# Layer 0 gathers and stores, layer 1 weight scaling and the attention normaliser issued at other points

### What does this kernel compute?

```python
# layer 0
xn = layernorm(x)
x = x + selective_scan_block(xn) + shared_expert(xn) + top2_of_8_experts(xn)
# layer 1
xn = layernorm(x)
q, k, v = split(xn @ Wqkv + bqkv)                      # 16 heads of 16
probs = softmax(q @ k.T / sqrt(16) + alibi, axis=-1)   # not causal
x = x + (probs @ v) @ Wout + bout + capacity_experts(xn)
```

### Which lines change?

Five things are placed elsewhere.

1. Layer 0 scan: the row table is completed ahead of the last output group, its conversion to row numbers stands ahead of VectorE's last two adds, and the first two row gathers are issued inside this phase.
2. Routed experts to shared expert: the wait for the last two row stores leaves the SP program and stands in front of the shared expert's gathers.
3. Shared expert: the gate and up weights come in two pieces each (128 columns, then 384) with a semaphore for each piece, in place of four pieces behind one count.
4. Layer 1: the scaling of the query weights, with its wait for four loads, moves from ahead of the tile loop to behind tile 16.
5. Attention: the sums lie on 128x384 in place of 96x512 and are inverted in eight pieces, between the maxima of pairs 25 and 26; the inverse rows are read back one pair later each, and only once the maxima of the next pair have landed.

```diff
@@ scan phase, GpSimd
+            pool.wait_ge(token_ready, 1)
+            for s in range(XN):
+                pool.wait_ge(xn_stored[s], stored(NT // XN - 1))
+            for s in range(2):
+                weights["start"]["gather"](pool, s, s)
@@ scan phase, TensorE
                 out(g)
-                place(g - 1)
-            place(GROUPS - 1)
-            nc.tensor.matmul(ps_table, const["ones"], zeros[:], start=False, stop=True).then_inc(table_done, 1)
+                if g < GROUPS - 1:
+                    place(g - 1)
+                if g == GROUPS - 2:
+                    place(GROUPS - 2)
+                    place(GROUPS - 1)
+                    nc.tensor.matmul(ps_table, const["ones"], zeros[:], start=False, stop=True).then_inc(table_done, 1)
@@ scan phase, VectorE
-            dve.wait_ge(table_done, 1)
-            step(V.tensor_copy(T[:, 0:2 * NB], ps_table))
-            step(V.scalar_tensor_tensor(route["token"][:, 0:NB], table[:, 1, :], float(P), table[:, 0, :], ALU.mult, ALU.add))
+                if g == NC // W - 3:
+                    dve.wait_ge(table_done, 1)
+                    step(V.tensor_copy(T[:, 0:2 * NB], ps_table))
+                    step(V.scalar_tensor_tensor(route["token"][:, 0:NB], table[:, 1, :], float(P), table[:, 0, :], ALU.mult, ALU.add))
+                    dve.sem_inc(token_ready, 1)
@@ shared expert, SyncE
-            for i in range(IC):
-                for name, sem in (("g", loaded[0]), ("u", loaded[1])):
-                    sp.dma_start(raw[name][:, :, columns(i)], w[name][:, :, columns(i)]).then_inc(sem, 16)
+            for n, cols in enumerate((slice(0, P), slice(P, I0))):
+                for name in ("g", "u"):
+                    sp.dma_start(raw[name][:, :, cols], w[name][:, :, cols]).then_inc(loaded[name][n], 16)
@@ shared expert, GpSimd
+            for sem, count in rows_stored:
+                pool.wait_ge(sem, count)
             by_twos(pool, GROUPS, gather)
@@ shared expert, ScalarE
-                    act.wait_ge(sem, 16 * IC)
+                    if i < 2:
+                        act.wait_ge(loaded[name][i], 16)
@@ routed experts, SyncE
-            sp.wait_ge(y_stored[0], stored(BLOCKS0 // 2))
-            sp.wait_ge(y_stored[1], stored(BLOCKS0 // 2 - 1))
@@ layer 1, VectorE
-            dve.wait_ge(loaded, 16 * 4)
-            V.tensor_tensor(wqk[:, :, 0:D], wqk[:, :, 0:D], spread(q_unit_row[:], 1, [P, HC, D]), ALU.mult).then_inc(scaled, 1)
...
                 keep_logits(i, i % XN, i // XN)
+                if i == NT // 2:
+                    dve.wait_ge(loaded, 16 * 4)
+                    V.tensor_tensor(wqk[:, :, 0:D], wqk[:, :, 0:D], spread(q_unit_row[:], 1, [P, HC, D]), ALU.mult).then_inc(scaled, 1)
+                    V.tensor_scalar(bqk[:, 0:HC], bqk[:, 0:HC], q_unit[:, 0:1], None, ALU.mult).then_inc(scaled, 1)
@@ attention, SyncE
-                if s == 1:
-                    sp.wait_ge(inverse_ready, 1)
-                    sp.dma_start(r_dram[0:EARLY * HEADS, :].rearrange("h (a t) -> (h a) t", t=512), inverse[:]).then_inc(inverse_stored, 16)
                 if s == 2:
+                    sp.wait_ge(inverse_ready, PIECES)
+                    sp.dma_start(all_rows(r_dram), inverse[:]).then_inc(inverse_stored, 16)
+                if s == 3:
                     sp.wait_ge(inverse_stored, 16)
+                    sp.wait_ge(max_loaded[(s + 1) % 2], (p + 1) // 2 * MAX_LOADS + MAX_LOADS)
                     load_inverse(0)
-                if s == 3:
-                    load_inverse(1)
...
                 maxima(p + 1, s + 1)
-                if s == 0:
-                    load_inverse(2)
+                if s < 2:
+                    sp.wait_ge(max_loaded[(s + 1) % 2], (p + 1) // 2 * MAX_LOADS + MAX_LOADS)
+                    load_inverse(s + 1)
@@ attention, VectorE
+            def invert(n):
+                if n == 0:
+                    dve.wait_ge(sums_loaded, 16)
+                cols = slice(n * EACH // PIECES, (n + 1) * EACH // PIECES)
+                V.reciprocal(inverse[:, cols], sums[:, cols]).then_inc(inverse_ready, 1)
...
                 for kb in range(1, QT):
                     maxima(p, s, kb, more)
+                    if isinstance(p, int) and p - EARLY * 8 in (1, 2) and kb >= QT // 2:
+                        invert((p - EARLY * 8 - 1) * QT // 2 + kb - QT // 2)
...
-                if p == EARLY * 8 + 1:
-                    dve.wait_ge(sums_loaded, 16)
-                    V.reciprocal(inverse[:], sums[:]).then_inc(inverse_ready, 1)
```

More of the change, by code:

```diff
@@ L231, in norm_route_and_scan @@
         dest = m.sb(f"dest0", [P, NC])
-        keep = m.sb(f"keep0", [P, NC])
         row_i = m.sb(f"row_i0", [P, NC], I32)
@@ L245, in norm_route_and_scan @@
         first_tables, rest_tables = m.sem("first_tables_loaded"), m.sem("rest_tables_loaded")
-        totals_read, early_used = m.sem("totals_read"), m.sem("early_tiles_used")
+        totals_read, early_used, token_ready = m.sem("totals_read"), m.sem("early_tiles_used"), m.sem("token_ready0")
         wz = m.sb("w_z", [P, HC, D])
@@ L641, in _, with shared_expert @@
                     one_hots(g + 2)
-            dve.wait_ge(table_done, 1)
-            step(V.tensor_copy(T[:, 0:2 * NB], ps_table))
-            step(V.scalar_tensor_tensor(route["token"][:, 0:NB], table[:, 1, :], float(P), table[:, 0, :], ALU.mult, ALU.add))
-def shared_expert(nc, signals, X, xnT, w, route, y_dram, stats):
+                if g == NC // W - 3:
[3 more added lines that the diff above has]
+                    dve.sem_inc(token_ready, 1)
+def shared_expert(nc, signals, X, xnT, w, route, y_dram, stats, rows_stored):
     N = 512
@@ L668, in shared_expert @@
         first_added, back_added = m.sem("back_first_added"), m.sem("back_added")
-        loaded = m.sems("shared_w_loaded", 3)
+        loaded = {name: m.sems(f"shared_w{name}_loaded", 2) for name in ("g", "u")}
+        down_loaded = m.sem("shared_wd_loaded")
         w_high, w_low, x_high, x_low = m.sem("shared_w_high"), m.sem("shared_w_low"), m.sem("shared_x_high"), m.sem("shared_x_low")
@@ L678, in _ @@
         def _(sp):
-            for i in range(IC):
-                for name, sem in (("g", loaded[0]), ("u", loaded[1])):
-                    sp.dma_start(raw[name][:, :, columns(i)], w[name][:, :, columns(i)]).then_inc(sem, 16)
-            sp.dma_start(raw["d"][:], w["d"]).then_inc(loaded[2], 16)
+            for n, cols in enumerate((slice(0, P), slice(P, I0))):
+                for name in ("g", "u"):
+                    sp.dma_start(raw[name][:, :, cols], w[name][:, :, cols]).then_inc(loaded[name][n], 16)
+            sp.dma_start(raw["d"][:], w["d"]).then_inc(down_loaded, 16)
         @block.tensor
@@ L765, in _ @@
             for i in range(IC):
-                for name, parts, sem in (("g", wg, loaded[0]), ("u", wu, loaded[1])):
-                    act.wait_ge(sem, 16 * IC)
+                for name, parts in (("g", wg), ("u", wu)):
+                    if i < 2:
+                        act.wait_ge(loaded[name][i], 16)
                     nc.scalar.copy(parts["high"][:, :, columns(i)], raw[name][:, :, columns(i)]).then_inc(w_high, 1)
-            act.wait_ge(loaded[2], 16)
+            act.wait_ge(down_loaded, 16)
             nc.scalar.copy(wd["high"][:], raw["d"][:]).then_inc(w_high, 1)
@@ L840, in _, with routed_start, gather @@
             software_pipelined(dve, GROUPS, gated, add)
+def routed_start(signals, m, route, xn_dram, nc):
+    ids = [m.sb(f"row_tokens{s}", [P, 1], I32) for s in range(2)]
+    xg = [m.sb(f"rows{s}", [P, D]) for s in range(2)]
+    ids_ready, gathers, gathered = signals.sem("ids_ready"), signals.sem("gathers"), signals.gather_sems("gathered", 2)
+    def gather(pool, i, s):
+        nc.gpsimd.tensor_copy(ids[s][:], route["token"][:, bass.ds(i, 1)]).then_inc(ids_ready, 1)
+        pool.wait_ge(ids_ready, i + 1)
+        pool.sem_inc(gathers, 1)
+        nc.gpsimd.indirect_dma_start(xg[s][:], None, xn_dram, bass.IndirectOffsetOnAxis(ap=ids[s][:, 0:1], axis=0)
+                                     ).then_inc(gathered[s], 16)
+    return {"gather": gather, "rows": xg, "gathered": gathered}
 def routed_experts(nc, signals, X, w, route, xn_dram, y_dram, const):
@@ L849, in routed_experts @@
         wg, wu, wd, w_loaded = w["wg"], w["wu"], w["wd"], w["loaded"]
-        ids = [m.sb(f"row_tokens{s}", [P, 1], I32) for s in range(2)]
-        xg = [m.sb(f"rows{s}", [P, D]) for s in range(2)]
+        xg, gathered = w["start"]["rows"], w["start"]["gathered"]
         xt = [m.sb(f"rows_t{s}", [P, HC, P]) for s in range(2)]
@@ L856, in routed_experts @@
         yr = [m.sb(f"y_rows{s}", [P, D]) for s in range(2)]
-        ids_ready, gathers, gathered = m.sem("ids_ready"), m.sem("gathers"), m.gather_sems("gathered", 2)
         xt_done, xt_ready, g_done, u_done = m.sem("rt_xt_done"), m.sem("rt_xt_ready"), m.sem("rt_g_done"), m.sem("rt_u_done")
@@ L886, in gather, with add_bias @@
```

(41 more changed lines are left out.)

### Where does the old version spend its time?

How to read it: one execution, slowest core, us unless ns; L and a number is a source line. 1 busy time by engine, 2 the same in 40 slices (tenths; PEclk the granted TensorE clock), 3 DMA queues, 4 the chain that set the end, 5 groups by cost and what they waited for, 6 DMA issues and landing times. The chain is left out here.

```text
span 1789.8 us, 34436 instructions
## 1 busy us (share of the span) xinstructions
PE 1653.4 (92%) x11322; PEld 1005.7 (56%) x11323; DVE 1112.7 (62%) x1603; ACT 864.2 (48%) x1648; POOL 438.0 (24%) x654
## 2 busy tenths in 40 slices
PE   5897999999997899697899789999999999999998
PEld 5564666666664788553799444444444444444435
DVE  5762222222222577686656678888888888887763
ACT  3411222222221333242444068888888888886672
POOL 0002222222221345003640112222222222221220
PEclk9998999999999999799899689999999999998899
DMA  5621111111112222367653253434334334335524
GB/s 178 230 91 30 46 44 45 47 44 44 47 44 59 64 60 70 95 230 261 161 173 127 56 95 82 80 81 80 81 80 80 80 80 80 81 92 96 112 79 147
DMA packets 108628, 167.88 MB, mean 94 GB/s; under 512 B 23012, under 2 KB 72292, under 8 KB 108140
## 3 DMA queue, kind: packets, MB, share of 16 engines
q1 hardware_dynamic: 90588, 132.39, 28.1%
q0 software_dynamic: 10512, 28.72, 6.5%
q10 hardware_dynamic: 7424, 5.35, 0.9%
HBM read 119.45 MB, written 46.42 MB: 93 GB/s over the span
## 5 line engine op out<-in xcount | busy, mean ns | idle before, releaser
L1846 DVE TENSOR_REDUCE top<-ps_attn 128x2 f32<-128x1024 f32 x512 | 602.4, 1220 | 96.6 <-PE ps_attn L1719 58.5
L1830 ACT ACTIVATE prob<-ps_attn 128x512 f32<-128x512 f32 x1024 | 556.2, 595 | 201.7 <-PE ps_attn L1749 145.2
L1742 PE MATMUL ps_attn<-q_stack,k_stack 54*128 54x512 f32 (+3 forms) x1408 | 261.6, 412 | 23.7 <-ACT prob L1830 10.7
L1742 PEld LDWEIGHTS ps_attn<-q_stack,k_stack 54*128 54x128 f32 x1408 | 120.6, 188 | 289.4 <-ACT prob L1830 267.8
L1762 PE MATMUL ps_attn<-prob,v_stage 128*32 128x512 f32 x2048 | 278.6, 617 | 0.0
L1719 PE MATMUL ps_attn<-k_stack,q_stack 52*128 52x512 f32 (+3 forms) x1408 | 218.6, 389 | 18.6 <-DVE top L1846 7.7
L1008 DVE TENSOR_TENSOR hidden<-silu,ps_routed 128x512 f32<-128x512 f32 x71 | 48.8, 688 | 211.7 <-PE ps_routed L929 211.7
L1719 PEld LDWEIGHTS ps_attn<-k_stack,q_stack 52*128 52x128 f32 x1408 | 128.2, 197 | 51.0 <-DVE top L1846 34.3
L1669 POOL TENSOR_SCALAR moe_part<-moe_rows,gate 128x256 f32<-128x256 f32 x64 | 61.3, 963 | 380.4 <-PE ps_attn L1762 363.3
L929 PE MATMUL ps_routed<-wg,rows_t 128*128 x284 | 135.6, 600 | 1.0 <-issue 0.5
L938 PE MATMUL ps_routed<-wd,hidden_t 128*128 x568 | 134.3, 379 | 1.0 <-DVE hidden_t L1013 1.0
(11 more groups left out here) (290 smaller groups left out, 2489.9 us busy)
## 6 DMA issues: line engine op xcount, KB each, us to landing
k_stack<-k_dram SPq DMA_DIRECT2D x192, 128.0 KB
y_rows_dram<-y_rows SPq DMA_DIRECT2D x71, 128.0 KB, 1.7
xn_rows_dram<-xn_stage SPq DMA_DIRECT2D x64, 128.0 KB, 1.7
wi_raw<-in_wi SPq DMA_DIRECT2D x8, 1024.0 KB, 5.3
wo_raw<-in_wo SPq DMA_DIRECT2D x8, 1024.0 KB, 7.8
q_dram<-qk_part SPq DMA_DIRECT2D x16, 512.0 KB, 3.4
k_dram<-qk_part SPq DMA_DIRECT2D x16, 512.0 KB, 3.5
q_stack<-q_dram SPq DMA_DIRECT2D x64, 128.0 KB
```

Of the source, the lines that this page charges most:

```text
L1742: last = T.matmul(ps[:, banks[h], a - half * 512:b - half * 512], ks[s][tile, side, kb * P:(kb + 1) * P].bitcast(F22), qs[s][tile, a:b].bi ...
L1830: nc.scalar.activation(prob[n % PROBS][:, c, :], ps[:, SCORE_BANKS[(4 * n + c) % 3], :], ACT.Exp, scale=UNIT[c % 2]).then_inc(exp_ready, 1)
L1846: V.reduce_max(top[:, half, :, qb], ps[:, 2 * half:2 * half + 2, :], AX.X).then_inc(s1_read, 1)
```

### What were the times without the change?

| what | value |
|---|---|
| median of three runs (lowest to highest) | 1790.65 us (1788.04 to 1792.04) |
| the profiled execution | 1791.6 us, span 1789.8 us, mean granted TensorE clock 0.961 |
| TensorE busy | 1653.4 us, 92% of the span |
| VectorE busy | 1112.7 us, 62% |
| ScalarE busy | 864.2 us, 48% |
| reciprocal of the sums (L1907) | one, 96x512, 3.34 us, at 1615.1 us |
| VectorE idle before each pair of row maxima in undisturbed attention | 0.30 to 0.45 us |

### What happened to the run time?

The edit saved 0.89% of the run time.

| | before | changed |
|---|---|---|
| median (lowest to highest), four runs each | 1789.35 us (1787.06 to 1792.04) | 1774.55 us (1771.63 to 1776.40) |
| profiled span | 1789.8 us | 1773.8 us |
| mean granted clock | 0.961 | 0.967 |

The ratio of the runs is 0.9911, with a 95% interval of 0.9891 to 0.9932: faster by about 16 us (12 to 20), outside the range of the prediction, which wanted 25 us. From here on the maxima of a pair are named by the pair that uses them.

A forecast was written before the change was run, and what follows sets the result against it. TensorE, busy 92% of the span, stands still at four changed places, so the end follows those waits. Attention about 12, routed experts 5.5, shared expert 5 and layer 1 2.5 sum to 25 us: 1765.7 us; predicted 1765.5, range 1758 to 1773.

The forecast's parts named there:

- the three starts: Starts of the routed experts (5.5 us), shared expert (5 us) and layer 1 (2.5 us), where shorter TensorE waits were forecast.
- Attention, forecast 12 us: Attention: 14.9 us lost over three pairs comes back, less 1.5 us for reciprocal pieces and 1 us for inverse rows.
- 1.5 us aside for the reciprocal's pieces: Attention: eight reciprocals of 48 columns, about 0.4 us each, as long as VectorE's idle time between maxima; 1.5 us kept.
- 1 us for inverse rows that meet later loads: Attention: a cost of 1 us for inverse rows that now meet the loads of output rows.
- the forecast's 14.9 us: Attention before the change: loss over three pairs, the reciprocal's pair and the next two, against 66.1 us undisturbed.
- Layer 0's experts: forecast 5.5 us: Routed experts: TensorE waited 5.5 us for first gathered rows; gathers beside the last output group give 4 to 5 us, plus clock.
- the 2 us hoped for from the clock: Routed experts: up to 2 us more if the engine's clock, low after the wait for gathered rows, stays up.
- Shared expert: forecast 5 us: First matmul of the shared expert, after 10.2 us without one, comes 5 us earlier.
- the two reasons of the forecast: Shared expert: barrier no longer waits for a store (about 1.7 us); only two of eight weight loads must land first (3 us).
- Layer 1: forecast 2.5 us: Layer 1: VectorE's wait for the scaling's loads held TensorE 3.8 us; 2.5 us gained, as later stores queue behind those loads.
- The strongest way to the other side: Attention: short reciprocals and SyncE's waits delay loads and maxima for five pairs, 6 us each: 30 us back, 1796 us.

### Why was the prediction right or wrong?

The direction was right and the size was not: the change gave 14.8 us by the medians and 16.0 us between the two profiled executions, where 25 us were forecast. Of the 9 us that are missing by the profiles, 6 lie in attention and 3 in the three starts. The main cause is a stall of 9.5 us that the changed kernel has late in attention, where the forecast had none.

**Attention, forecast 12 us, got 6.0 us (5.3 us up to the last maxima and 0.7 us behind them).** This is the step that failed. In the kernel before, the pair with the single reciprocal of 3.34 us took 7.8 us more than an undisturbed pair of 22.04 us, and the next two pairs, behind maxima that landed late, took 7.0 us more. The forecast took both losses for cured, set 1.5 us aside for the reciprocal's pieces and charged 1 us for inverse rows that meet later loads.

The first half held: the 7.8 us came back whole. Each piece of 48 columns took 0.44 us, at the upper end of VectorE's idle time between two maxima (0.30 to 0.45 us), and the pairs kept 22.04 us; the 1.5 us set aside were not needed. The second half did not hold: the loss of 7.0 us did not go, it became one of 9.5 us, and 7.8 less 2.5 us is the 5.3 us that attention gained up to its last maxima. The new stall comes when the maxima that pair 29 needs land 6.07 us after their last issue. The inverse rows of the first batch had only moved to the front of the operand load of pair 31, and the maxima were issued behind both. With the inverse rows read one pair later, where no operands are loaded, every pair took 22.05 us and the stall was gone, which shows that this meeting makes the stall. The kernel then took 1770.61 us and not 9.5 us less than 1774.55 us, since the end of attention took 3.8 us longer: there the last sums stood behind inverse rows and output rows. The forecast had priced only a meeting with output rows, and in the changed kernel that one cost no stall. The waits for landed maxima, which the change put ahead of every read of inverse rows, have no part in the gain: without them the kernel took 1773.75 us, and the stall was 6.3 us.

**Why so few bytes cost so much.** The maxima are 16 KB a pair, but they stand in one queue behind 1 MB of inverse rows and more than 1 MB of operands, and these are spread unevenly. In stretches of the trace the mean busy share of the 16 DMA engines was 0.48 from the issue of the inverse rows on, and again 0.48 when the maxima were being issued; behind each operand load it stood at 0.14. With the inverse rows read from a source whose slowest dimension is 16 and not 8 the stall fell to 4.4 us and the median to 1767.41 us. With the doubled query rows loaded by two DMAs the share of 0.14 fell to 0.02 and the stall to 4.7 us; the median of 1768.20 us has a second source, a stop of 5.0 us at attention's start that went too. That start, where operands of several pairs are loaded one behind the other, was no part of the change and no term of the forecast. The Trainium skill, page DMA: Bandwidth & Descriptors, section "Why a DMA increments its semaphore by 16 and not by 1", has the rule: a DMA uses the largest number of engines up to 16 that divides the slowest dimension of both its access patterns, and from SyncE the lowest-numbered ones. By that rule the inverse rows go through 8 engines and the doubled query rows through 2, which are among those 8. The shares of this trace agree with 8 and 2 of 16 (0.48 and 0.14, and 0.02 once the 2 is gone; 0.48 and 0.51 in the half microseconds from 1644.5 to 1645.5 us, while the inverse rows alone were under way); which engines they are it does not show.

**A stall costs more than its wait.** In the changed kernel TensorE stood for 6.0 us at the late maxima and lost 9.5 us, because the granted clock was at its lower level, 1.2 GHz, for a while after it; the stretch of 22 us around it has a mean of 0.69. With the rows stored twice it waited 1.7 us and lost 4.4; with the query rows in two DMAs it waited 3.5 us and lost 4.7. In the kernel before, the reciprocal made TensorE stand for only 2.1 us (1.51 and 0.62 us), and 7.8 us were lost. How much the clock adds differs from execution to execution: with attention put back as it was, the three disturbed pairs lost 9.4 us in place of 14.8 us. That trace is of the fastest of ten executions and the one of before is an ordinary one, so it is not shown that the forecast's 14.9 us were too high as a mean; they were one reading of a loss that varies by several us, and the forecast gave them no spread.

**The three starts, forecast 13 us, got 10.0 us.** With attention put back as it was, the kernel took 1779.78 us against 1791.52 us, which is 10.0 us (7.2 to 13.1) for them by the ratio. The parts below are read from single traces.

- Layer 0's experts: forecast 5.5 us, got 3.1 us. The gathers do run beside the last output group, but the barrier behind the phase opened 2.6 us after VectorE's last instruction in place of 0.5 us. With only one gather ahead it opened after 0.5 us again: the second gather holds it. TensorE had idled for 4.3 us, and the first expert matmuls still ran slowly (3.77 us for four, as before; the next group of four took 1.98 us), so the 2 us hoped for from the clock did not come.
- Shared expert: forecast 5 us, got 5.2 us at its first matmul, by the two reasons of the forecast. Without the wait for the last row stores the phase opened 0.8 us behind ScalarE's last copy in place of 2.1 us, and with the weights in pieces the first matmul followed 3.8 us behind the first load in place of 7.7 us. Of this, 0.8 us was lost again before layer 1; that was not traced.
- Layer 1: forecast 2.5 us, got 1.8 us (up to 3.1 us in other executions). With the scaling moved behind tile 16, TensorE's wait at the third tile fell from 3.8 to 0.8 us; two tiles later VectorE waited 1.17 us for a row store that stood behind the same loads, as the forecast had it.

The strongest way to the other side, in which the pieces and SyncE's waits delay five pairs and take 30 us back, did not come about, but its second half names the real loss: maxima issued late or landing late. They were not issued late by a wait: SyncE issued them from 1658.52 us, right behind their transposition. One issue took 3.74 us where its siblings took about 0.6; why was not tested.

### What carries over to other kernels?

A small transfer that the next stage waits for can be far later than the bytes ahead of it in its queue say; here it behaved as if it waited for the fullest DMA engine. Before a bulk load is moved off one stall, look what stands behind it at the new place, and whether its slowest dimension lets it use all engines. When a share of DMA time stands still at a half or an eighth with work waiting, look for a source that is broadcast by a small outermost dimension; here one such DMA split in two, the same bytes, gave half of one stall back and took away a second that lay in another place. After such an edit compare all stages and not only the one aimed at. And read in a stall's length what the clock added as a part that comes and goes, and give it a spread in the forecast.

### What did the runs show of the hardware?

- Reciprocals on VectorE cost by columns, not by partitions: 96x512 took 3.34 us, 112x128 0.95 us, 16x128 0.94 us and 128x48 0.44 us, about 6.2 ns for each further column (3.34 less 0.44 us over 464 columns). Laying the same 49,152 sums on 128 partitions in place of 96 made eight pieces of 0.44 us, together 3.5 us, no shorter than the one; what helped was that they fit between other work.
- A SyncE issue of a small DMA took 0.61 to 0.65 us as a rule and once 3.74 us, with a DMA share near a half (0.48) around it.
- A phase whose GpSimd ends with two gathers opened its barrier 2.2 us after the last gather's instruction was done (145.79 to 147.95 us). With one gather in that phase, the other behind the barrier, it opened 0.5 us after VectorE's last instruction.
- TensorE's granted clock fell to the lower of its two levels behind stops and made them dearer: 1.7 us of waiting became 4.4 us, 2.1 became 7.8, and 6.0 became 9.5. It did not fall behind every stop: with attention as before TensorE waited 1.9 us (to 1038.23 us), and the clock read 1.00 from 1038 to 1044 us.
